# Sums over partitions two steps behind their masks and maxima, and the condition first in SyncE's queue, in a routed MLP kernel

### What does this kernel compute?

```python
def _gemma_mlp(x, gate_w, up_w, down_w):
    g = jnp.einsum('bsh,hi->bsi', x, gate_w)
    u = jnp.einsum('bsh,hi->bsi', x, up_w)
    return jnp.einsum('bsi,ih->bsh', jax.nn.gelu(g, approximate=True) * u, down_w)
...
rw = jax.nn.softmax(router_logits.astype(jnp.float32), axis=-1)
w, sel = jax.lax.top_k(rw, TOP_K)          # TOP_K = 2
w = w / w.sum(axis=-1, keepdims=True)
...
dense_w = jnp.zeros((B, E), x.dtype).at[jnp.arange(B)[:, None], sel].add(w)
def step(acc, params):
    g, u, d, we = params
    return (acc + we[:, None, None] * _gemma_mlp(x, g, u, d), None)
out, _ = jax.lax.scan(step, jnp.zeros_like(x), (skill_gate, skill_up, skill_down, dense_w.T))
out = out + _gemma_mlp(x, shared_gate, shared_up, shared_down)
...
x = x + out
```

### What does the change do?

Four of the five sums behind the first (those at steps 10, 13, 15 and 20) move one step on. The maxima of the last group of x move from step 11 to step 12, and two tables made from the scales, on GpSimd, one step on. The DMA of the logits is issued by SyncE ahead of the shared weights instead of by ScalarE behind the first piece of x.

```diff
-        TOP_AT = {1: (2,), 3: (3, 4), 10: (5,), 11: (6, 7)}
+        TOP_AT = {1: (2,), 3: (3, 4), 10: (5,), 11: (6,), 12: (7,)}
         TOP_OF = {FIRST: 3 + XF, X_NEXT: 3 + XA, X_REST: 3 + G}
         K_STEPS = [5, 10, 15]
         MASK_AT = {3: X_NEXT, 9: K_GATE, 12: X_REST, 14: K_UP, 19: K_DOWN}
-        SPREAD_AT = {4: X_NEXT, 10: K_GATE, 13: X_REST, 15: K_UP, 20: K_DOWN}
+        SPREAD_AT = {4: X_NEXT, 11: K_GATE, 14: X_REST, 16: K_UP, 21: K_DOWN}
         ROUTE_AT = 6
         ROUTED_AT = 11
 
-        TABLE_AT = {4: X_NEXT, 14: X_REST}
-        SKILL_TABLES_AT = 22
+        TABLE_AT = {4: X_NEXT, 15: X_REST}
+        SKILL_TABLES_AT = 23
...
         @block.sync
         def _(sp):
+            sp.dma_start(logits[:, :], cond).then_inc(cond_in, 16)
             for q in (GATE, UP, DOWN):
                 sp.dma_start(wsh32[:, q * I:(q + 1) * I], shared[:, q * I:(q + 1) * I]).then_inc(sh_in[q], 16)
...
         @block.scalar
         def _(act):
             act.dma_start(xT32[:, 0:GN], xT[:, 0:GN]).then_inc(x_in[0], 16)
-            act.dma_start(logits[:, :], cond).then_inc(cond_in, 16)
             act.wait_ge(consts, 1)
```

### What does the profiler show before the change?

One profiled execution on the slowest core, in us unless ns is written; L12 is line 12 of the kernel. 1 busy time (PEld: TensorE's weight loads), 2 busy tenths in 40 slices (PEclk: granted clock), 3 DMA queues, 4 the chain that ended last, 5 costly groups with the idle time before them and its releaser, 6 DMA issues.

```text
span 214.3 us, 6672 instructions
## 1 busy us (share of the span) xinstructions
PE 204.9 (96%) x2695; PEld 164.7 (77%) x2695; DVE 122.9 (57%) x217; ACT 133.9 (62%) x217; POOL 116.8 (54%) x129
## 2 busy tenths in 40 slices
PE   7799999789899999999999999999999999999995
PEld 2344445345344458899999999999999999999994
DVE  0898747779599888754444444444444444444451
ACT  2573665577979888755655655655655655655650
POOL 3021635247647995775565565565565565565562
DMA  5999600000000000000010010010010010010011
GB/s 189 408 440 422 257 2 0 0 3 0 2 0 2 3 0 0 3 3 3 2 52 3 3 52 3 0 52 3 3 54 3 0 52 3 3 50 6 0 52 52
DMA packets 2813, 11.70 MB, mean 55 GB/s; under 512 B 352, under 2 KB 608, under 8 KB 2400
## 3 DMA queue, kind: packets, MB, share of 16 engines
q1 hardware_dynamic: 2592, 11.01, 12.8%
q10 hardware_dynamic: 192, 0.26, 0.3%
HBM read 9.18 MB, written 2.10 MB: 53 GB/s over the span
## 4 chain that ended last, share of the span: by engine, by line
PE 75%; ACT 1%; DVE 1%; issue 0%
PE o_ps L664 7%; PE g_ps L644 7%; PE u_ps L644 7%; PE u_ps L646 7%; PE o_ps L662 7%; PE g_ps L646 7%; PE u_ps L645 7%; PE g_ps L645 7%; PE o_ps L663 7%; PE o_ps L625 2%; PE o_ps L626 2%; PE o_ps L627 2%; PE u_ps L613 2%; PE u_ps L612 2%; PE u_ps L614 2%; PE g_ps L614 1%
## 5 line engine op out<-in xcount | busy, mean ns | idle before, releaser
L303 POOL TENSOR_TENSOR h<-h 128x512 f16<-128x512 f32 x92 | 108.1, 1182 | 83.3 <-ACT h L340 61.2
L457 DVE SCALAR_TENSOR_TENSOR h<-gel,sk_factor,u_ps 128x512 f32<-128x512 f32 x64 | 47.8, 747 | 67.5 <-PE u_ps L646 37.8
L335 ACT ACTIVATE gel<-g_ps,sk_gate 128x512 f32<-128x512 f32 x64 | 43.9, 687 | 50.0 <-PE g_ps L646 50.0
L340 ACT CAST h<-h 128x512 f16<-128x512 f32 x92 | 56.0, 609 | 1.9 <-DVE h L457 1.8
L644 PE MATMUL g_ps<-x,wsk 128*128 128x128 f16 x256 | 46.2, 219 | 0.0
L644 PE MATMUL u_ps<-x,wsk 128*128 128x128 f16 x256 | 46.2, 219 | 0.0
L645 PE MATMUL g_ps<-x,wsk 128*128 128x128 f16 x256 | 46.1, 219 | 0.0
L645 PE MATMUL u_ps<-x,wsk 128*128 128x128 f16 x256 | 46.1, 219 | 0.0
L646 PE MATMUL g_ps<-x,wsk 128*128 128x128 f16 x256 | 46.1, 219 | 0.0
L646 PE MATMUL u_ps<-x,wsk 128*128 128x128 f16 x256 | 46.1, 219 | 0.0
L662 PE MATMUL o_ps<-h,wsk 128*128 128x128 f16 x256 | 45.9, 219 | 0.0
(11 more groups left out here) (103 smaller groups left out, 308.2 us busy)
## 6 DMA issues: line engine op xcount, KB each, us to landing
wsk<-skills SPq DMA_DIRECT2D x3, 2048.0 KB, 16.8
outT<-xT SPq DMA_DIRECT2D x7, 256.0 KB, 2.0
xT<-xT SPq DMA_DIRECT2D x2, 768.0 KB, 7.3
wsh<-shared SPq DMA_DIRECT2D x3, 256.0 KB, 4.4
xT<-xT ACTq DMA_DIRECT2D x1, 256.0 KB, 4.3
xT<-xT SPq DMA_DIRECT2D x1, 256.0 KB, 5.1
outT<-xT SPq DMA_DIRECT2D x1, 192.0 KB, 2.9
outT<-xT SPq DMA_DIRECT2D x1, 64.0 KB, 1.8
```

The lines of the kernel that those rows point to most:

```text
L303: nc.gpsimd.tensor_tensor(hidden_lo(t), hidden_full(t), hidden_hi(t), ALU.subtract).then_inc(lo_ok, 1)
L335: nc.scalar.activation(gel[:, t % NG, :], g_ps[t % 2][:, :], ACT.Gelu_apprx_tanh, scale=scale).then_inc(gelu_ok, 1)
L340: nc.scalar.copy(hidden_hi(t), hidden_full(t)).then_inc(hi_ok, 1)
L457: nc.vector.scalar_tensor_tensor(out=h32[:, t % N32, :], in0=gel[:, t % NG, :], scalar=factor, in1=u_ps[t % 2][:, :], op0=ALU.mult, op1=AL ...
```

### How long did it take before?

| | |
|---|---|
| time, median of 3 (lowest to highest) | 215.7 us (215.69 to 215.87) |
| the profiled execution: time, span | 216.1 us, 214.3 us |
| TensorE busy | 204.9 us (96%) |
| VectorE busy | 122.9 us (57%) |
| ScalarE busy | 133.9 us (62%) |
| GpSimd busy | 116.8 us (54%) |
| granted TensorE clock | 1.00 |

### Faster or slower?

New time over old: 0.982, so faster.

The changed kernel took 212.03 us (median; 211.68 to 212.29) against 215.78 us for the kernel before on the same chip: 3.75 us less, a ratio of 0.982 with a 95% interval of 0.980 to 0.984. The profiled execution took 212.29 us with a span of 210.5 us (before 216.1 and 214.3), the granted TensorE clock 1.00 in both.

A forecast was written before the change was run, and what follows sets the result against it. The prediction took TensorE to bound the kernel and summed 3.1 us from the middle plus 0.5 at the start minus 0.2 for new waits to 3.4 us gained, so 212.3 us, range 211.2 to 213.8 us.

The forecast's parts named there:

- TensorE bounds the kernel: Whole kernel: TensorE is busy for 96% of the span, so the end moves by what its gaps in the first 60 us lose.
- The four gaps: TensorE's idle at the sums of steps 10, 13, 15 and 20: 3.6 us idle, about 4.2 us start to start.
- step 15 keeps 1.1 us: Step 15: Gram matmuls still wait for VectorE's mask, met one half-step later than the sum did; 1.1 us of waiting stays.
- the middle: The four later sums, put off one step: a gain of 3.1 us.
- new waits: TensorE's waits on the hidden product, with VectorE more closely pressed: 0.2 us left for them.
- One step is enough: Putting sums off one step, about 2 us, hides the sums of steps 11, 14 and 21.
- At the start: Before the first sum: logits issued about 0.43 us earlier; of TensorE's 1.40 us idle, 0.4 to 0.9 goes, taken as 0.5.
- The later weights delay TensorE: At the start: shared weights issued about 0.43 us later, which delays TensorE's first matmul.
- The strongest way to a slower kernel: VectorE sets the pace from 31 to 60 us, 3.6 us return, weights add 0.4: 216.1 us; chance of slower 0.02.

### Why was the prediction right, and which step was mis-sized?

The forecast was 212.3 us (211.2 to 213.8), the measured time 212.03 us against 215.78. The main cause of the 3.75 us is that TensorE stands idle far less at the sums over partitions, which wait for VectorE's masks of the Gram matrices and its squared maxima. With only the sums, maxima and tables moved the kernel took 213.19 us, and its trace shows the stretch from the first sum to the matmuls behind the last one 2.71 us shorter; with only the logits' DMA moved it took 214.96 us, with the four later waits unchanged at 0.47, 1.42, 0.71 and 1.00 us. In the changed kernel TensorE's last matmul starts 3.55 us earlier, 0.95 us from the start and 2.60 us from what follows.

- *TensorE bounds the kernel, so each gap counts in full.* Right but for 0.1 us. With the sum behind the mask of step 19 alone put back into step 20, TensorE waited 1.00 us again, 1.16 us from start to start, and the time rose from 212.03 to 213.31 us, which is 1.16 us when each is set against the kernel before on its own chip. Up to the last matmul of the kernel 1.05 us of the gap lasted.
- *The four gaps are worth 4.2 us; step 15 keeps 1.1 us; the middle gives 3.1 us, less 0.2 for new waits.* Close: the forecast of 2.9 us net stands beside 2.71 us, of which 2.60 last to the end. At step 15, TensorE now waits 0.85 us (1.01 from start to start) for the mask of step 14, since the first Gram matmul of the third kind of weight shares that mask's buffer. VectorE came to the mask 0.97 us earlier, counted from the first sum, where some 1.2 was forecast. Moving this sum alone would not have been enough: the wait passed to the next instruction that needed the same mask. With that Gram matrix started a step later, the wait was gone and the stretch from the first sum to the last 1.02 us shorter.
- *One step is enough for the sum of step 14.* This missed. The sum still waits 0.33 us (0.49 from start to start). That, with only 0.1 us of waiting for the hidden product (at step 24), is what the 0.2 us set aside had to cover. The squares of the maxima end at 39.91 us though they are three columns wide. Timeline of DVE and POOL in the changed kernel:

```profile
38.73 1.16 POOL L304 TENSOR_TENSOR h<-h 128x512 f16<-128x512 f32 x1 [3.89 <-DVE x L418]
...
39.22 0.69 DVE L393 TENSOR_TENSOR top<-top 128x3 bf16<-128x3 f32 x1
```

  The same operation took 0.14 us before, where no GpSimd instruction ran beside it. Here it takes 0.69 us and ends 0.02 us after GpSimd's subtraction, which began first. At 0.14 us it would have ended at 39.36, before TensorE's own time for the sum (39.48). With only the logits' DMA moved the operation again took 0.14 us, and with only the sums moved again 0.69 us. The cause is read from the traces; no run took GpSimd's instruction away.
- *At the start 0.4 to 0.9 us goes, taken as 0.5.* Under-sized, and for the wrong reason. It was reckoned from an issue 0.43 us earlier. But the logits were used 2.91 us earlier (2.46 instead of 5.37 us), of which 0.43 us is the issue and 2.5 us a quicker landing: 1.7 us instead of 4.2 us. The first sum came 0.95 us earlier, and VectorE was no longer last there: TensorE's four f32 products were. With this move alone the first sum came 1.02 us and the end 0.83 us earlier. These sizes are those of single executions. In four traces with the logits first from SyncE the first sum starts between 9.02 and 9.56 us, in two with the old order at 10.10 and 10.28. In two of the four (9.02 and 9.56) it waited 0.33 and 0.20 us for VectorE after all, whose last maximum had waited 0.55 and 1.16 us for the second piece of x. The Trainium skill ("DMA: Bandwidth & Descriptors", section "Queues, rings and completion order") says that a DMA's semaphore lands only after every earlier write of the same DMA engine, in whatever queue. That agrees with the 4.2 us behind the first piece of x and 2.5 us ahead of it in the same ScalarE queue; it would also let two DMAs issued at the same moment delay each other. Both arrangements with the logits first have such a neighbour of 256 KB in the other queue, at 1.7 and at 2.5 us, and no run separates what makes the difference.
- *The later weights delay TensorE.* Not shown. The first matmul of the products did not start later (4.80 instead of 5.03 us). The fourth f32 product started at 8.48 instead of 7.87 us, as the first product's two matmuls took 2.05 instead of 1.29 us. But with the weights in their old place it started at 8.62 us in the trace with only the sums moved, and with the weights later at 8.40, 7.67 and 8.34 us in three more. The spread between executions is as large as the difference.
- *The strongest way to a slower kernel, VectorE setting the pace.* It did not come: in the stretch from 45 to 62 us TensorE went from 15.55 of 17 us busy to 17.00 of 17, VectorE from 13.27 to 14.42. It is near, though. With the wait of step 15 removed as well, TensorE came 0.24 us late at step 24 instead of 0.09, and the kernel took 211.45 us, 0.58 us less by the medians, with intervals that overlap (0.9791 to 0.9816 and 0.9804 to 0.9841 of the kernel before). TensorE's trace keeps 0.88 of the 1.02 us.

Open is why the kernel with the logits first in ScalarE's queue scattered between 211.85 and 214.61 us while the changed kernel stayed within 0.6 us; no trace of a longer execution was taken.

### What carries over to other kernels?

In a software pipeline with in-order queues, list every instruction that waits for the same producer before moving one of them: the wait goes to the next in line, here from a sum to a Gram matmul. Price such a gap from start to start, not by the idle time alone (1.16 against 1.00 us here), and charge it to the engine that bounds the kernel. A tiny load that heads a serial chain belongs in front of the large loads; what counts is when it lands (1.7 against 4.2 us), not the 0.4 us of issue.

### What did the runs show of the hardware beyond that?

Some small VectorE operations stretch when a GpSimd instruction already runs. The 128x3 operations that take 0.14 to 0.17 us alone took 0.69 us (started at 39.22, GpSimd busy from 38.73 for 1.16 us), and in the kernel before 1.14 us (started at 43.27, GpSimd from 43.23 for 1.16 us):

```profile
43.19 0.17 DVE L411 TENSOR_SCALAR i_bits<-e_bits 128x3 int32<-128x3 uint32 x1
...
43.23 1.16 POOL L303 TENSOR_TENSOR h<-h 128x512 f16<-128x512 f32 x1 [1.88 <-DVE wsk L424]
43.27 1.14 DVE L412 TENSOR_SCALAR s_bits<-e_bits 128x3 int32<-128x3 uint32 x1
```

Both ended 0.02 us after GpSimd's. Not every operation does this. In the changed kernel, beside GpSimd, the 128x3 operation that reads `n_ps` in PSUM kept its 0.15 us, the next one waited, and the same operation on 128x1 kept its 0.15 us while GpSimd ran from 47.89 to 49.05:

```profile
41.90 2.28 POOL L304 TENSOR_TENSOR h<-h 128x512 f16<-128x512 f32 x2 [2.01 <-DVE wsk L424]
42.34 0.15 DVE L408 TENSOR_SCALAR e_bits<-n_ps 128x3 uint32<-128x3 uint32 x1
42.52 0.56 DVE L411 TENSOR_SCALAR i_bits<-e_bits 128x3 int32<-128x3 uint32 x1
...
48.17 0.15 DVE L411 TENSOR_SCALAR i_bits<-e_bits 128x1 int32<-128x1 uint32 x1
```

The Trainium skill ("SBUF — State Buffer", section "SBUF: two separate sides") describes an exclusive lock on a port pair shared with GpSimd, held for the whole instruction of whichever engine starts first. On VectorE's side it concerns operations in a mode that uses both port pairs, or with two inputs in SBUF. The squares of the maxima have two such inputs, so their 0.69 us agrees; which of the scale operations fall under it, no run here separates. So a tiny VectorE operation on the critical path can cost most of a GpSimd instruction.
